# Sixteen-head attention: scores and maxima on the two row halves of TensorE, the split of the maxima on GpSimd

### What is the reference?

```python
def _L3_xattn_ref(q, k, v, Wq, bq, Wk, bk, Wv, bv, Wo, bo):
    def proj(x, W, b):
        return (x @ W.T + b).reshape(bs, -1, HEADS, D_K).transpose(0, 2, 1, 3)
    qh, kh, vh = proj(q, Wq, bq), proj(k, Wk, bk), proj(v, Wv, bv)
    scores = jnp.einsum('bhqd,bhkd->bhqk', qh, kh) / jnp.sqrt(jnp.float32(D_K))
    attn = jax.nn.softmax(scores, axis=-1)          # L1: scores above the diagonal are -inf first
    out = jnp.einsum('bhqk,bhkd->bhqd', attn, vh)
    return out.transpose(0, 2, 1, 3).reshape(bs, -1, D_MODEL) @ Wo.T + bo
```

### What was edited?

A head pair now lies on the two halves of the 128 rows: tiles `ql` and `kl` hold four pairs of parts (64 rows a head), `qr` and `kr` the other two pairs and the three rows of the maximum (35 rows a head). The maxima take only the four pairs; a score is the sum of a matmul over four pairs and one over two pairs. The order of TensorE's work is rewritten in half steps so that neighbours use opposite halves and different banks; the causal mask is added in two matmuls of 64 columns on the half of its head. The values move to the end of a key tile. The split of the maxima runs on GpSimd, and their turning comes one key tile later. A group is loaded by 18 DMAs; the six early groups are loaded one per batch during the projections.

```diff
-PAIRS = ((0, 0), (0, 1), (0, 2), (1, 0), (1, 1), (2, 0))
-KS = DH * len(PAIRS)
-KM = KS + 3
+HALF = P // 2
+KR = 2 * DH
+KM = KR + 3
 ...
 def load_group(sp, a, n):
 ...
+    slot, own, two = n % RING, slice(2 * hg, 2 * hg + 2), 2 * DH
+    for c in range(2):
+        at = c * HALF
+        q, k = (a.d[name][b].rearrange("r (d l) c t -> c (r d) l t", d=DH)[c][:, own] for name in "qk")
+        for tile, row, part in ((a.ql, 0, q[0:two]), (a.ql, two, q[0:two]),
+                                (a.kl, 0, k[0:two]), (a.kl, two, k[DH:two]), (a.kl, two + DH, k[0:DH]),
+                                (a.qr, 0, q[two:two + DH]), (a.qr, DH, q[0:DH]),
+                                (a.kr, 0, k[0:DH]), (a.kr, DH, k[two:two + DH])):
+            sp.dma_start(tile[at + row:at + row + part.shape[0], slot], part).then_inc(a.s_slot[slot], 16)
-GROUP_LOADS = 16 * (len(PAIRS) + 3)
+GROUP_LOADS = 16 * 18
 ...
             def _(sp):
 ...
-                        for early in range(HG * (n - 1), min(HG * n, RING)):
-                            load_group(sp, a, early)
+                    if 0 < n <= RING:
+                        load_group(sp, a, n - 1)
 ...
-        if kt == 0 and 0 <= step - 1 < NG:
+        if kt == 1 and 0 <= step - 1 < NG:
             out.append(("turn", step - 1, 0))
 ...
+            @block.gpsimd
+            def _(pool):
+                go = Steps(pool, s.pool)
+                for n in range(NG):
+                    wait_used(pool, ("max", n, NU - 1))
+                    if n >= 2:
+                        wait_used(pool, ("turn", n - 2, 0))
+                    m = mm[:, n % 2]
+                    go(nc.gpsimd.tensor_copy(m[:, :, 0], nm[:, n % 2]))
+                    go(nc.gpsimd.tensor_tensor(nr[:], nm[:, n % 2], m[:, :, 0], ALU.subtract))
+                    go(nc.gpsimd.tensor_copy(m[:, :, 1], nr[:]))
+                    nc.gpsimd.tensor_tensor(m[:, :, 2], nr[:], m[:, :, 1], ALU.subtract).then_inc(s.mm, 1)
+                    pool.wait_ge(s.mm, n + 1)
 ...
+                def maximum(step, i):
 ...
+                    last = nc.tensor.matmul(o[:, 0:keys], a.ql[own_rows(j), slot, j // 2, t * P:(t + 1) * P],
+                                            a.kl[own_rows(j), slot, j // 2, 0:keys], start=True, stop=not causal)
 ...
+                def four_pairs(n, kt, pair, j):
+                    lo = kt * P if causal else 0
+                    nc.tensor.matmul(pST[:, pair, j, lo:S], a.kl[own_rows(j), n % RING, pair, kt * P:(kt + 1) * P],
+                                     a.ql[own_rows(j), n % RING, pair, lo:S], start=True, stop=False)
+                def two_pairs(n, kt, pair, j):
+                    lo = kt * P if causal else 0
+                    return nc.tensor.matmul(pST[:, pair, j, lo:S], a.kr[own_rows(j, KM), n % RING, pair, kt * P:(kt + 1) * P],
+                                            a.qr[own_rows(j, KM), n % RING, pair, lo:S], start=False, stop=not causal)
+                def half_step(step, n, kt, pair):
+                    i = NT * kt + 2 * pair
+                    scoring, leading = 0 <= n < NG, step < NG
+                    if leading:
+                        maximum(step, i)
+                    if scoring:
+                        if kt == 0 and pair == 0:
+                            pe.wait_ge(mr[n % 2], 32 * (n // 2) + 32)
+                        wait(pe, s.exp, 2 * (n * NT + kt) + pair - 1)
+                        four_pairs(n, kt, pair, 1)
+                    if leading:
+                        mask_maximum(step, i)
+                    if scoring:
+                        four_pairs(n, kt, pair, 0)
+                        two_pairs(n, kt, pair, 1)
+                        last = two_pairs(n, kt, pair, 0)
                         if causal:
+                            masked(pST[:, pair, 1], kt * P, 1, a.half_q)
+                        else:
+                            last.then_inc(s.ST, 1)
+                    if leading:
+                        maximum(step, i + 1)
+                    if scoring and causal:
+                        masked(pST[:, pair, 0], kt * P, 0, a.half_q).then_inc(s.ST, 1)
+                    if leading:
+                        mask_maximum(step, i + 1)
 ...
-                        if 0 <= n < NG:
-                            scores(n, kt, 0)
-                        maxima(step, NT * kt)
-                        if 0 <= n < NG:
-                            scores(n, kt, 1)
-                        maxima(step, NT * kt + 1)
-                        if 0 <= k - 1 < NG * NT:
-                            values(k - 1)
-                        maxima(step, NT * kt + 2)
+                        half_step(step, n, kt, 0)
                         for what, i, j in extras(step, kt):
 ...
-                        maxima(step, NT * kt + 3)
+                        half_step(step, n, kt, 1)
+                        if 0 <= k - 1 < NG * NT:
+                            values(k - 1)
 ...
-                    if step < NG:
-                        split_maxima(step)
```

More of the change, by code:

```diff
@@ L441, in head_attention @@
         a.V = sb(tag + "_V", [P, B, NT, NH, VW])
-        a.qs, a.ks = sb(tag + "_qs", [P, RING, 4, S], BF16), sb(tag + "_ks", [P, RING, 4, S], BF16)
+        a.ql, a.kl, a.qr, a.kr = (sb(f"{tag}_{n}", [P, RING, 2, S], BF16) for n in ("ql", "kl", "qr", "kr"))
         a.w = norm_scratch(sb, tag, B * NT)
@@ L446, in head_attention @@
             a.mask_q, a.mask_k = sb(tag + "_mask_q", [P, P], BF16), sb(tag + "_mask_k", [P, P], BF16)
+            a.half_q, a.half_k = sb(tag + "_half_q", [P, 2, P], BF16), sb(tag + "_half_k", [P, 2, P], BF16)
         if kind == "self":
@@ L475, in projecting_heads @@
     names = ("load", "const", "scaled", "dve", "xn", "xT", "xTc", "cT", "cTc", "q", "qsw", "k", "ksw", "v", "vc", "qm", "qr",
-             "km", "kr", "qf", "kf", "qa", "qb", "qc", "qd", "ka", "kb", "kc", "kd", "wq0", "wq1", "wk0", "wk1", "kv0", "kv1")
+             "km", "kr", "qf", "kf", "qa", "qb", "qc", "qd", "ka", "kb", "kc", "kd", "wq0", "wq1", "wk0", "wk1", "kv0", "kv1", "half")
     Sems = namedtuple("Sems", names)
@@ L543, in _ @@
                         sp.wait_ge(s.wk0 if n == 1 else s.wk1, NW)
-                        for early in range(HG * (n - 1), min(HG * n, RING)):
-                            load_group(sp, a, early)
+                    if 0 < n <= RING:
+                        load_group(sp, a, n - 1)
+                if causal:
+                    sp.wait_ge(s.const, 7)
+                    for half, mask in ((a.half_q, a.mask_q), (a.half_k, a.mask_k)):
+                        for c in range(2):
+                            for h in range(2):
+                                sp.dma_start(half[c * HALF:(c + 1) * HALF, h], mask[h * HALF:(h + 1) * HALF]).then_inc(s.half, 16)
+                    sp.wait_ge(s.half, 16 * 8)
                 for name in "qk":
@@ L553, in _ @@
                 pool.wait_ge(s.const, 1)
-                nc.gpsimd.memset(a.ks[KS:P], 1.0).then_inc(s.const, 1)
+                nc.gpsimd.memset(a.kr[KR:HALF], 1.0).then_inc(s.const, 1)
                 pool.wait_ge(s.const, 2)
+                nc.gpsimd.memset(a.kr[HALF + KR:P], 1.0).then_inc(s.const, 1)
+                pool.wait_ge(s.const, 3)
                 if causal:
                     nc.gpsimd.memset(a.mask_q[:], 0.0).then_inc(s.const, 1)
-                    pool.wait_ge(s.const, 3)
+                    pool.wait_ge(s.const, 4)
                     nc.gpsimd.memset(a.mask_k[:], 0.0).then_inc(s.const, 1)
-                    pool.wait_ge(s.const, 4)
+                    pool.wait_ge(s.const, 5)
                     nc.gpsimd.affine_select(out=a.mask_q[:], in_=a.mask_q[:], compare_op=ALU.is_ge, fill=MASKED, base=0,
@@ L705, in _ @@
                 all_x = g.x
-                dve.wait_ge(s.const, 2)
+                dve.wait_ge(s.const, 3)
                 def norm(n):
@@ L807, in attending @@
     self_attn, causal, biased = kind == "self", kind == "causal", kind == "biased"
-    names = ("zero", "S", "used_dve", "used_act", "dve", "mm", "mw0", "mw1", "mr0", "mr1", "ST", "exp", "pv", "oev", "stats")
+    names = ("zero", "S", "used_dve", "used_act", "dve", "pool", "mm", "mw0", "mw1", "mr0", "mr1", "ST", "exp", "pv", "oev", "stats")
     Sems = namedtuple("Sems", names)
@@ L824, in extras, with max_unit @@
         if 0 <= b < B and k < 3:
-            out += {(0, 1): [("back", b, 0)], (0, 2): [("back", b, 1)], (0, 3): [("back", b, 2)], (1, 1): [("back", b, 3)],
-                    (1, 2): [("front", b, 0)], (1, 3): [("front", b, 1)], (2, 1): [("out", b, 0)],
-                    (2, 2): [("out", b, 1)]}.get((k, kt), [])
-        return out
+            out += {(0, 2): [("back", b, 0)], (0, 3): [("back", b, 1)], (1, 0): [("back", b, 2)], (1, 2): [("back", b, 3)],
+                    (1, 3): [("front", b, 0)], (2, 0): [("front", b, 1)], (2, 2): [("out", b, 0)],
+                    (2, 3): [("out", b, 1)]}.get((k, kt), [])
+        return out
```

(70 more changed lines are left out.)

### What did one profiled run look like?

How to read it: one execution, slowest core, us unless ns; L and a number is a source line. 1 busy time by engine, 2 the same in 40 slices (tenths; PEclk the granted TensorE clock), 3 DMA queues, 4 the chain that set the end, 5 groups by cost and what they waited for, 6 DMA issues and landing times. The chain is left out here.

```text
span 4118.3 us, 55134 instructions
## 1 busy us (share of the span) xinstructions
PE 3429.1 (83%) x18602; PEld 2193.9 (53%) x18602; DVE 2332.4 (57%) x5829; ACT 1489.0 (36%) x2154; POOL 714.7 (17%) x693
## 2 busy tenths in 40 slices
PE   5678999899999589998499577769968999957994
PEld 5432333378888444555466344458855233326883
DVE  6667888632224446775511277745256888855334
ACT  0134666522223034554121122213413566633441
POOL 0100000011123200000066200013340000016637
PEclk9887999989999788999599799979988899977997
DMA  3144722032147152221534200023526122125776
GB/s 113 47 123 166 251 78 62 12 123 95 63 165 247 50 165 75 73 72 27 171 68 89 64 11 15 6 85 118 169 90 188 52 57 63 49 73 166 236 207 200
DMA packets 250869, 430.65 MB, mean 105 GB/s; under 512 B 48502, under 2 KB 170550, under 8 KB 248406
## 3 DMA queue, kind: packets, MB, share of 16 engines
q1 hardware_dynamic: 162742, 287.79, 22.8%
q0 software_dynamic: 38912, 92.32, 8.0%
q10 hardware_dynamic: 48960, 47.20, 3.4%
HBM read 269.74 MB, written 186.78 MB: 111 GB/s over the span
## 5 line engine op out<-in xcount | busy, mean ns | idle before, releaser
L1045 DVE TENSOR_REDUCE a_nm<-a_pR 128x1 f32<-128x512 f32 (+3 forms) x1536 | 877.6, 618 | 151.9 <-PE a_pR L911 81.4
L1008 ACT ACTIVATE a_P<-a_pST 128x1024 f32<-128x1024 f32 (+3 forms) x768 | 663.2, 914 | 405.4 <-PE a_pST L934 255.1
L911 PE MATMUL a_pR<-a_ks,a_qs 96*128 96x512 bf16 (+3 forms) x1536 | 551.8, 372 | 35.4 <-DVE a_pO L1036 28.5
L934 PE MATMUL a_pST<-a_qs,a_ks 99*128 99x512 bf16 (+3 forms) x1536 | 435.9, 357 | 7.0 <-DMA a_qs<-a_dm 5.7
L911 PEld LDWEIGHTS a_pR<-a_ks,a_qs 96*128 96x128 bf16 x1536 | 145.0, 98 | 451.0 <-DVE a_nm L1045 304.2
L948 PE MATMUL a_pO<-a_P,a_V 128*17 128x512 f32 (+3 forms) x3072 | 365.7, 548 | 1.4 <-ACT a_P L1008 1.3
L934 PEld LDWEIGHTS a_pST<-a_qs,a_ks 99*128 99x128 bf16 x1536 | 149.8, 99 | 138.0 <-ACT a_P L1008 12.7
L2594 PE MATMUL m0s_pY<-m0s_W,m0s_hT 128*128 x768 | 179.8, 389 | 0.2 <-issue 0.2
L2053 PE MATMUL m3s_pH<-m3s_W,m3s_xTs 128*128 x704 | 172.3, 388 | 1.7 <-issue 1.7
L1622 POOL DMA_INDIRECT m1e_rows<-m_dxn,m_token x64 | 61.8, 966 | 638.4 <-POOLq L1468 619.2
L1714 DVE TENSOR_SCALAR m1e_y<-m1e_pY,m_gain 128x256 f32<-128x256 f32 x64 | 31.0, 484 | 226.1 <-PE m1e_pY L1676 226.1
(11 more groups left out here) (538 smaller groups left out, 6368.9 us busy)
## 6 DMA issues: line engine op xcount, KB each, us to landing
a_qs<-a_dq SPq DMA_DIRECT2D x576, 64.0 KB, 2.3
m0s_rows<-expert_rows SPq DMA_DIRECT2D x48, 512.0 KB, 4.0
m3s_rows<-expert_rows SPq DMA_DIRECT2D x88, 256.0 KB, 3.5
expert_y<-m3s_ysb ACTq DMA_DIRECT2D x88, 256.0 KB
a_dq<-a_qp SPq DMA_DIRECT2D x72, 256.0 KB, 4.2
a_dk<-a_kp SPq DMA_DIRECT2D x72, 256.0 KB, 2.4
a_ks<-a_dk SPq DMA_DIRECT2D x96, 192.0 KB, 3.1
a_ks<-a_dk SPq DMA_DIRECT2D x96, 128.0 KB, 3.0
```

The costliest lines, as they stand in the source:

```text
L911: last = nc.tensor.matmul(o[:, 0:keys], a.qs[0:KS, slot, j, t * P:(t + 1) * P], a.ks[0:KS, slot, j, 0:keys], start=True, stop=not causal)
L934: last = nc.tensor.matmul(o[:, lo:S], a.ks[0:KM, slot, 2 * pair + j, kt * P:(kt + 1) * P], a.qs[0:KM, slot, 2 * pair + j, lo:S], start=Tru ...
L1008: nc.scalar.activation(Pb[:, k % 2, 2 * pair:2 * pair + 2, lo:S], pST[:, pair, :, lo:S], ACT.Exp, scale=float(DH) ** -0.5).then_inc(s.exp, 1)
L1045: nc.vector.tensor_reduce(nm[:, step % 2, t, j:j + 1], bank(unit)[:, 0:keys], AX.X, ALU.max, negate=True).then_inc(s.used_dve, 1)
```

### How fast was the old version?

| | |
|---|---|
| median of three runs | 4118.06 us |
| the profiled execution: its time, its span | 4119.98 us, 4118.3 us |
| TensorE, VectorE, ScalarE, GpSimd busy over the span | 3429.1, 2332.4, 1489.0, 714.7 us |
| `a0`, 560 to 620 us: TensorE, VectorE, ScalarE busy | 58.95, 51.35, 39.25 us, clock granted 1.00 |
| `a1`, 1660 to 1720 us: the same | 59.66, 44.40, 33.96 us, clock granted 1.00 |
| `a3`, 3380 to 3440 us: the same | 59.05, 51.69, 40.25 us, clock granted 1.00 |
| `a0`, 400 to 760 us: the four operations of the split on VectorE | 4.6, 4.5, 4.5 and 4.6 us |
| `a0`, 400 to 760 us: VectorE's normalising and adding | 6.4, 11.0, 8.3 and 9.0 us |

### Faster or slower?

Change in run time: +0.75%.

The kernel with the change takes 4147.66 us (median of four runs, 4145.05 to 4150.72) against 4117.97 us before: a ratio of 1.0075, 95% interval 1.0058 to 1.0093. It is slower, by 29.7 us. The profiled execution has a span of 4147.8 us, 29.5 us more than before.

The account below looks back on a forecast made before the run. TensorE was taken to bound the two attentions without a mask. From 4118 us, 36 us came off each of these two and 3 us off the causal attention, giving 4043 us, between 3985 and 4112 us.

Parts of the forecast that it names:

- 18 loads a group double SyncE's issuing and fit in a step: SyncE's queue: eighteen loads a group instead of nine double its issuing, held to fit in a step; no time was added.
- the two row halves overlap: TensorE, attentions without a mask: twelve matmuls a tile, two at a time, take 1.30 us, 0.43 us less a tile.
- The rival: TensorE: halves do not overlap, 2.60 instead of 1.73 us a tile, about 4340 us; slower by over 0.2% had chance 0.21.
- Two thirds of the ideal gain: Each attention without a mask: 36 us taken of the ideal 55 us, for VectorE then stands close behind.
- VectorE close behind TensorE: Attentions without a mask: four reduces take 2.53 us, with the other VectorE work about 2.9 us a tile.
- The 3 us for the causal attention: Causal attention: gains only 3 us, as each half step issues fourteen short matmuls instead of eight, half the new ones masks.

### Why was the prediction wrong?

The forecast was 4043 us, 75 us faster; measured were 29.7 us slower. The main cause of the measured outcome is SyncE's queue of DMA issues: the change loads a group of four heads by 18 DMAs instead of nine and fetches the maxima's rows by two DMAs instead of one. In the causal attention the 26 steps that load a group then took 12.6 us in the mean, with SyncE issuing or waiting for its own store throughout; they had taken 11.4 us before, and take 10.2 us when these loads are left out. The self attention lost 20.9 us, the causal one 26.5 and the two projections ahead of the causal and the biased one 16.5 together; the biased attention gained 34.4. Issuing six of the 18 loads from ScalarE instead, with nothing else changed, took the causal attention from 376.7 to 328.3 us and brought the kernel to 4078.31 us, 0.992 times the kernel before (0.9897 to 0.9943).

**The step that failed** is the sentence that 18 loads a group double SyncE's issuing and fit in a step. It was held, not summed, and a sum from the trace of before would have shown how tight it was. An issue takes about 0.45 us (2.62 us for six), so 18 are 8.1 us. To them come the store of the maxima (0.3 us), the wait until it has landed (34 us in 31 steps, 1.1 us each), and the load of the rows (0.24 us). That is 9.7 us of a step that took 11.4 us before and was meant to take less. With the loading alone put into the kernel before, the causal attention still took 349.9 us against 350.2: there 18 loads just fitted. In the changed kernel the other engines need less time for such a step, 10.2 us as measured without the loads, while SyncE needed 12.6 us; three more things cost time on its queue:

- The rows of the maxima are now two DMAs of 0.69 us each, where one had taken 0.24 us: with the gap between them 1.2 us more a step. The 18 loads, some of which take 1 to 2 us, filled 9.4 us of a causal step in the mean and not 8.1. No run tests the rows' loads by themselves.
- In the first twelve steps of the self attention, SyncE also issues the filling stores (0.56 us), and the maxima's store lands late: SyncE issued one at 431.87 us and the rows only at 438.19 us, 6.3 us later. These twelve steps took 203.8 us, where they had taken 165.5; the other 19 took 240.6 us instead of 258.0, so the stage lost all of its time at its start. TensorE's granted clock was 0.88 between 400 and 600 us, and 1.00 from 600 to 740 us, when the filling was over. Before the change the wait for the store was as long, 5 to 10 us in eight of the twelve steps, and mostly fitted in.
- The six early groups, loaded one per batch by twice the DMAs, hold up the loads of the keys' and values' input on the same queue. In the stretch from the first split keys to the first turned maxima of the causal attention TensorE waited for that input four times, 19.9 us in all, instead of once, 16.5 us. The projections ahead of the causal and the biased attention grew by 7.7 and 8.8 us. With the loading alone put into the kernel before, they grew by 7.3 and 6.8 us, and that kernel as a whole by 28 us, at a ratio of 1.0068. Why the growth is more than the added wait is not shown.

**That the two row halves overlap** was assumed and is right: six 512-column matmuls on alternating halves start within 0.45 us, where one had started every 0.217 us. The rival, that they would run one after the other and cost 111 us an attention, did not happen.

**Two thirds of the ideal gain, 36 us in each attention without a mask**, came true in the biased one, 413.3 to 378.9 us, 34.4 us less. But it was put down to TensorE alone. With the split of the maxima put back on VectorE the stage took 394.3 us: the move to GpSimd is worth 15.4 us, and the rest of the change, the row halves and the new order of TensorE's work, the other 19.0, about half of the 36 forecast for it. So the agreement is in part luck: the prediction saw VectorE close behind TensorE and still gave its relief no term. In the self attention most of the gain was there, and was lost to SyncE: without the loads beyond the first six groups that stage took 390.9 us instead of 423.5 before, with them 444.4.

**The 3 us for the causal attention** were mis-sized, and no sum was given for them. With the loads beyond the first six groups left out it took 315.4 us, 35 us less than the 350.2 before, so the new short matmuls can't have cost much. Of the six that a half step gained four are masks, not half as the prediction says. Four of 64 columns start within 0.04 us, where a 128-column matmul had started every 0.06 us. How much of the 35 us is the split's move was not measured. None of that reached the measured time; the stage took 376.7 us.

**What stays open**: the changed kernel with six loads on ScalarE's queue was expected to bring the self attention to 400 to 420 us and brought it to 428.7. All that the loads still cost there lies in the first twelve steps, those with the filling stores: they took 191.5 us, against 153.6 with the loads beyond the first six groups left out, and the other 19 steps took 237.2 us in both. In nine of the twelve SyncE's wait for the store of the maxima was 5 to 10 us with the loads and 2 to 5 us without them, so there the loads' traffic may well have a part; a run that takes the filling stores out of SyncE's way was not made. Nor is it shown why the rows' loads went from 0.24 to 0.69 us when their source was cut into pieces of one head.

### What carries over to other kernels?

An engine that only issues DMAs has a busy time too, though the profile's table of busy times has no row for it: count its issues per step, at the price that the trace shows for one (here 0.24 to 0.69 us), add the waits that stand in its program, and set the sum against the step that you hope for (10.2 us), not the one you have (11.4 us). When a tile is laid out anew, count the DMAs that fill it before you count the matmuls. If one queue is full and the DMA engines are not (DMA share 0.24 in the causal attention), let another engine issue some of the loads: here that took 48.4 us off the causal attention.

### What did the runs show of the hardware that was not expected?

- The time of an issue did not follow the size of the transfer. Loads of 64 KB and of 32 KB both took 0.42 us in the median on SyncE, now and then 1 to 2 us; a load of three rows in two pieces each, 6 KB, took 0.69 us, and one of three rows in one piece each, 12 KB, 0.24 us.
- On ScalarE the same issues took 0.40 us in the median, between exponentials, and the biased attention, with ScalarE 73% busy, did not grow for them (375.7 us against 378.9). Two of them, in the causal attention:

```profile
1708.08 0.31 ACTq L471 DMA_DIRECT2D a_kl<-a_dk  x1
...
1708.42 0.45 ACTq L471 DMA_DIRECT2D a_kl<-a_dk  x1
```

- A late DMA cost twice: where TensorE stalled for it, its granted clock was lower too, 0.92 in the causal attention against 1.00 before, from 1720 to 1780 us. It fell to 0.50 (1.2 GHz) for some microseconds after a stall in which TensorE was busy for 0.43 of 4 us. With six loads moved to ScalarE it was 1.00 (2.4 GHz) again in the same stretch.
